# Two mixture-of-experts routing stages: counts by one scan, one-hot tables shared among three engines, scatter rows computed in the experts' block

## The chip, the cores and the metric

One NeuronCore of a Trainium2 chip runs the whole program. The metric is the time of one execution on the device, in microseconds (us). Five engines work side by side, each through its own queue of instructions, and meet only at semaphores: TensorE (PE, matrix products; PEld is its weight load), VectorE (DVE), ScalarE (ACT), GpSimd (POOL) and SyncE (SP, which here only issues DMAs).

## The reference, cut to what matters

Two decoder layers work on x of shape (4, 512, 128): 2048 tokens, which the kernel holds as 16 groups of 128 (`TILES` = 16, `P` = 128). Each layer ends in a mixture of 8 experts. The two mixtures are

```python
# layer 0: two experts for each token
logits = x @ router_w + router_b
topv, topi = jax.lax.top_k(logits, 2)
topw = softmax(topv)
h = (x @ W2[e] + b2[e]) * silu(x @ W1[e] + b1[e])     # for the experts e in topi
out = sum over k of topw[k] * (h @ W3[e] + b3[e])
...
# layer 1: one expert for each token
e = argmax(x @ Wg + bg)
out = gelu(x @ W1[e]) @ W2[e]
```

The reference computes every expert for every token and picks afterwards. The kernel first sorts the tokens by expert, so that each expert sees only its own.

## The kernel before, in words

The program runs a chain of stages, each a block of five instruction streams with a barrier at its end: a long convolution, a cross attention, a grouped attention, the first mixture (`mixture` called with the name m2x, two experts per token), a hyperbolic attention, a memory attention, and the second mixture (`mixture` with m1x, one expert per token, `direct`). The order on each engine is the order of the code; no scheduler moves anything. Semaphores are waited for by hand: a `Chain` counts DVE's own finished instructions, `ch.tick` adds one, `ch.join` waits for all so far, and `ch.link` does both, so that a linked instruction ends before the next begins while ticked neighbours overlap.

`mixture` has two blocks. The **routing block** (tiles named m2x_r_ and m1x_r_) decides where each token goes; the **experts' block** (m2x_e_, m1x_e_) fetches 128 tokens at a time by an indirect DMA of POOL, runs one expert on them, and scatters the rows by another indirect DMA. There are `NT` such tiles: 39 in m2x and 23 in m1x. A barrier stands between the two blocks.

In the routing block, nearly everything is one chain on DVE:

- In m2x PE makes the logits (L1404), DVE takes the best two (L1432 to L1438). In m1x the stage ahead has done this already. `hot` (L1442) is a one-hot of the chosen expert, 16 groups by 8 experts.
- Counts along the 16 groups: DVE copies `both` into `scan` (L1448, L1450), doubles four times with a copy and an add each (L1453, L1454), and subtracts (L1459).
- PE sums over the 128 partitions in three products (L1413 to L1415); the totals per expert come last (L1415).
- DVE turns totals into tiles per expert (L1468 to L1478), adds the start of each expert (L1479, `place`), and reads off each token's slot (L1481, L1482), its tile `tilef` and its position within it `posf` (L1484 to L1487).
- DVE builds a one-hot over tiles, `hot_tile` (L1490, 128x1248 in m2x: 32 columns by 39 tiles), one one-hot over positions for each of the `top * TILES` columns, `at_pos` (L1492, 32 times 128x128 in m2x and 16 times in m1x), and two coded copies of `hot_tile`, `at_tile` (L1495, L1496). A last `memset` tells PE that all is there (`marked`, L1498).
- PE multiplies them (L1419) and so inverts the map: `psi` holds, for each slot, the token that fills it.
- While PE works, DVE makes the experts' numbers `eid` (L1500 to L1504). Then it decodes `psi` into `source` (which row to fetch) and `target` (which row to write), L1507 to L1529.

ACT and POOL have almost nothing to do in this block. In the experts' block POOL loads 6 (m2x) or 8 (m1x) tiles ahead (`load`, L1595), then alternates loads and stores (`store`, L1602 and L1605); DVE copies each tile's last-layer weights (`pick`, L1708 to L1715) and finishes the hidden and output rows.

Of the kernel before, what the change touches and what calls it, by code (L numbers as in the profile page):

```python
# [17 lines left out]
BF16 = mybir.dt.bfloat16  # L18
# [1295 lines left out]
def mixture(nc, ex, tok, tokT, ident, act_func, residual, x, out=None):  # L1314
# [5 lines left out]
    with Stage(nc, name) as st:  # L1320
# [9 lines left out]

        with Stage(nc, name + "_r") as s:
            ones = s.sb("ones", [P, P])
            lg = ex.lg if direct else s.sb("lg", [P, TILES, EXPERTS])
# [43 lines left out]
            with s.block() as block:  # L1377
# [10 lines left out]

                @block.scalar
                def _(act):  # L1390
# [4 lines left out]
                    if biases is not None:  # L1395
                        act.wait_ge(bias_turned, 1)
                        act.activation(bias_cols[:, :, :], psB[:, :, :], ACT.Copy)

                @block.tensor
                def _(pe):  # L1400
# [17 lines left out]
                    for n in range(top * TILES):  # L1418
                        mm = pe.matmul(psi[:, 0:2 * NT], at_pos[:, n, :], at_tile[:, n, :, :].rearrange("p d t -> p (d t)"),  # L1419
                                       start=(n == 0), stop=(n == top * TILES - 1))  # L1420
# [3 lines left out]
                def _(dve):  # L1424
                    ch = Chain(dve, dve_done)
                    ch.tick(dve.memset(ones[:, :], 1.0))
                    dve.wait_ge(params, ex.PARAMS)
                    if not direct:
# [2051 lines left out]
```

## Time and profile before

| what | us |
|---|---|
| median of three timed runs | 1268.97 |
| lowest and highest of them | 1265.51, 1272.53 |
| the profiled execution, first to last instruction (its only time) | 1266.5 |
| routing block of m2x, from the logits' sum to the last DVE instruction | 436.55 to 463.88 |
| routing block of m1x, from its first to its last DVE instruction | 1180.86 to 1196.40 |

A row of the timeline gives the start of an instruction (or of a run of equal ones), the time it took, its engine, line and operation, the tile it writes, the tiles it reads, the shapes (partitions x elements, type), and in brackets how long the engine had been idle and what ended that.

### The profile page before, as it was taken

The numbers are of one execution on the slowest core, as the hardware profiler recorded it, in microseconds if no ns is written. First come the engines' busy times: TensorE is split into PE (matmuls) and PEld (weight loads), VectorE is DVE, ScalarE is ACT, GpSimd is POOL, SyncE is SP. The second block draws the span as 40 slices with busy tenths as digits, with TensorE's granted clock in tenths as the row PEclk, the third lists the DMA queues.
The fourth block names the chain that finished last, engine by engine and source line by source line (L and its number), as shares of the span: only waits on it lengthen the run. The fifth ranks groups of instructions, "written<-read, shape, count | busy, mean of one in ns | idle before, by whom it ended". The sixth has DMA issues, their size and how long they took to land. (4 is left out here: it accounts for less than half of the span.)

```text
span 1266.5 us, 16784 instructions
## 1 busy us (share of the span) xinstructions
PE 946.7 (75%) x5214; PEld 468.2 (37%) x5214; DVE 950.0 (75%) x2076; ACT 789.3 (62%) x1041; POOL 572.7 (45%) x510
## 2 busy tenths in 40 slices
PE   5886964699998529994668857798888769358295
PEld 2444341455554419994311011121111112037195
DVE  5676778688884467776879879899999998956522
ACT  4303656266666304441556999999999999953032
POOL 0003200022222026662258598887888888310166
PEclk9887986599999659997765566555556665667589
DMA  6000000231110127773161000001100000021163
GB/s 191 15 1 1 0 1 18 92 87 55 38 38 2 59 79 224 238 228 112 52 194 59 26 25 25 25 25 34 40 25 25 25 25 1 0 75 50 55 191 94
DMA packets 62776, 80.72 MB, mean 64 GB/s; under 512 B 15125, under 2 KB 40139, under 8 KB 62560
## 3 DMA queue, kind: packets, MB, share of 16 engines
q1 hardware_dynamic: 53616, 67.33, 17.9%
q0 software_dynamic: 4336, 9.19, 2.3%
q10 hardware_dynamic: 4736, 3.15, 0.8%
q8 instruction: 42, 0.69, 0.2%
q14 instruction: 46, 0.38, 0.1%
HBM read 64.54 MB, written 15.34 MB: 63 GB/s over the span
## 5 line engine op out<-in xcount | busy, mean ns | idle before, releaser
L2848 POOL TENSOR_TENSOR hb_t<-hb_t,hb_r 128x512 f32<-128x512 f32 x248 | 356.2, 1474 | 78.0 <-ACT hb_r L2643 52.2
L2861 DVE TENSOR_SCALAR hb_dpos<-hb_psR 128x1024 f32<-128x1024 f32 x128 | 155.7, 1217 | 20.4 <-PE hb_psR L2568 14.9
L2592 PE MATMUL hb_psO<-hb_t,ha_va 128*9 128x512 f32 x512 | 111.2, 967 | 67.6 <-ACT hb_t L2678 61.1
L2869 DVE SCALAR_TENSOR_TENSOR hb_t<-hb_psR,hb_dpos 128x1024 f32<-128x1024 f32 x128 | 155.1, 1211 | 0.0
L2577 PE MATMUL hb_psR<-ha_q,ha_k 20*128 20x512 bf16 x256 | 125.2, 588 | 31.9 <-DVE hb_dpos L2861 31.9
L2164 ACT ACTIVATE ga_att<-ga_psB 128x512 f32<-128x512 f32 (+3 forms) x256 | 100.8, 454 | 67.7 <-PE ga_psB L2090 47.8
L2568 PE MATMUL hb_psR<-ha_q,ha_k 78*128 78x512 bf16 x256 | 124.5, 588 | 9.6 <-DVE hb_t L2869 3.6
L2185 DVE TENSOR_REDUCE ga_nm<-ga_psA 128x1 f32<-128x128 f32 (+3 forms) x256 | 113.0, 484 | 21.9 <-PE ga_psA L2068 20.5
L2678 ACT ACTIVATE hb_t<-hb_t 128x4096 f32<-128x4096 f32 (+2 forms) x32 | 111.2, 3523 | 0.0
L2035 POOL TENSOR_SCALAR_AFFINE_SELECT ga_att<-ga_att 128x512 f32<-128x512 f32 x48 | 30.4, 634 | 134.0 <-ACT ga_att L2164 134.0
L2878 DVE SCALAR_TENSOR_TENSOR hb_r<-hb_t 128x1024 f32<-128x1024 f32 x52 | 86.5, 1664 | 2.8 <-POOL hb_t L2848 2.8
L1684 ACT ACTIVATE m2x_e_act_out<-m2x_e_psU,m2x_e_bias 128x128 f32<-128x128 f32 x156 | 44.5, 368 | 56.6 <-PE m2x_e_psU L1637 56.4
L2649 ACT ACTIVATE hb_r<-hb_t 128x4096 f32<-128x4096 f32 x19 | 68.5, 3605 | 12.0 <-DVE hb_t L2869 12.0
L1595 POOL DMA_INDIRECT m2x_e_xt<-m2x_tokens,m2x_source x39 | 38.0, 973 | 78.3 <-POOLq L1377 57.9
L2650 ACT ACTIVATE hb_t<-hb_t,ha_one 128x4096 f32<-128x4096 f32 x19 | 70.2, 3693 | 0.0
L2090 PE MATMUL ga_psB<-ga_q,ga_k 75*128 75x512 bf16 (+2 forms) x192 | 63.0, 342 | 7.0 <-ACT ga_att L2164 6.9
L2673 ACT ACTIVATE hb_t<-hb_t 128x4096 f32<-128x4096 f32 x19 | 68.2, 3604 | 0.0
L2568 PEld LDWEIGHTS hb_psR<-ha_q,ha_k 78*128 78x128 bf16 x256 | 19.6, 113 | 130.9 <-issue 65.2
L2067 PE MATMUL ga_psA<-ga_mask_bf,ga_ident_bf 128*128 128x128 bf16 x256 | 59.6, 235 | 8.8 <-PEq L987 7.7
L2577 PEld LDWEIGHTS hb_psR<-ha_q,ha_k 20*128 20x128 bf16 x256 | 15.8, 103 | 134.7 <-DVE hb_dpos L2861 110.8
L2068 PE MATMUL ga_psA<-ga_k,ga_q 72*128 72x128 bf16 x256 | 59.5, 234 | 0.0
L1724 DVE SCALAR_TENSOR_TENSOR m2x_e_hT<-m2x_e_psG,m2x_e_bias,m2x_e_act_out 128x128 f32<-128x128 f32 x156 | 43.9, 344 | 17.2 <-PE m2x_e_psG L1643 15.4
(488 smaller groups left out, 2069.3 us busy)
## 6 DMA issues: line engine op xcount, KB each, us to landing
m2x_e_w<-in_L_ffn_W_dram SPq DMA_DIRECT2D x78, 256.0 KB
m1x_e_w<-in_L_ffn_W_dram SPq DMA_DIRECT2D x23, 256.0 KB
ga_q<-qx SPq DMA_DIRECT2D x48, 96.0 KB
ha_q<-hqx SPq DMA_DIRECT2D x48, 96.0 KB
ha_k<-hkx SPq DMA_DIRECT2D x48, 96.0 KB
hy_fwd<-in_const_fwd_dram SPq DMA_DIRECT2D x1, 2048.0 KB
f_down<-in_L_ffn_W_dram ACTq DMA_DIRECT2D x4, 512.0 KB, 4.3
hsx<-hp_aparts SPq DMA_DIRECT2D x6, 288.0 KB
```

The source lines that it names most:

```text
L2164: act.activation(att[:, g % 2, c, i, P * c:SEQ], psB[:, m % 3, P * c:SEQ], ACT.Exp, scale=SCALE).then_inc(b_exp, 1)
L2185: dve.tensor_reduce(nm[:, g % 2, i, c:c + 1], psA[:, (16 * it + n) % 3, 0:P * c + P], AX.X, ALU.max, negate=True).then_inc(a_max, 1)
L2568: mm = pe.matmul(psR[:, dist_slot(n), i, :], k[0:ROWS, it % 2, i0 + i, P * c:P * c + P], q[0:ROWS, it % 2, i0 + i, :], start=True, stop=True)
L2577: mm = pe.matmul(psR[:, side_slot(n), i, :], k[SIDE:SIDE + SROWS, it % 2, i0 + i, P * c:P * c + P], q[SIDE:SIDE + SROWS, it % 2, i0 + i, : ...
L2592: mm = pe.matmul(psO[32 * i:32 * i + VW, :], va[:, CH * (it // G) + c, HPG * (it % G) + i, :], t[:, (2 * it + form) % T_QUADS, 2 * half + ...
L2649: act.activation(quad(r, it, form), quad(t, it, form), ACT.Sqrt)
L2650: act.activation(quad(t, it, form), quad(t, it, form), ACT.Sqrt, bias=one[:, 0:1]).then_inc(root_ready, 1)
L2678: act.activation(tt, tt, ACT.Exp, scale=-1.0 if by_product(it, form) else -2.0).then_inc(w_ready, 1)
L2848: half_sum = pool.tensor_tensor(tt, tt, rr, ALU.add)
L2861: dve.tensor_scalar(dpos[:, n % 2, :], psR[:, dist_slot(n), :, :].rearrange("p i t -> p (i t)"), 0.0, None, ALU.max).then_inc(dpos_ready, 1)
L2869: dve.scalar_tensor_tensor(out=unit(t, n), in0=psR[:, side_slot(n), :, :].rearrange("p i t -> p (i t)"), scalar=CAP, in1=dpos[:, n % 2, :] ...
L2878: dve.scalar_tensor_tensor(out=unit(r, n), in0=tt, scalar=1.0, in1=tt, op0=ALU.add, op1=ALU.mult).then_inc(m_ready, 1)
```

## The change

In both routing blocks:

- The tables `hot`, `both` and `place` are turned to experts by groups (128 x 8 x 16), so that the groups of one expert lie side by side. One `tensor_tensor_scan` with a table of zeros and ones, `resets`, that starts anew at each expert, takes the place of the copy, the four doublings and the subtraction. In m1x the one-hot is written straight into `both`.
- PE makes the totals first, into a PSUM bank of their own (`psn`), then the other two products with `less` (the triangle less one) in place of the triangle, which corrects for the scan including the token itself. DVE reads the totals from PSUM without a copy and needs no separate start per expert (`ends`). Two of the small rounding steps are fused into one.
- POOL now has instructions in the block: three tables at its start (`resets`, `less`, `ones`), and later the high halves of the codes, `at_tile[:, :, 0, :]` (two products in m2x, one in m1x).
- ACT makes a quarter of the `at_pos` one-hots (8 of 32 in m2x, 4 of 16 in m1x) as relu(1 - |count - position|), and the low halves of the codes. DVE makes the other three quarters.
- PE's products of L1419 wait for each one-hot by itself, in place of one signal for all.
- The decoding is shorter: `low` and `order` lead to `source`. What leads to `target` is moved into the experts' block, behind DVE's first `pick`, and POOL waits for it (`target_ready`) after its first 6 or 8 loads.
- The first mixture's softmax weights (`prob`) are made after the one-hots and no longer ahead of the counts.

The diff, cut to its core:

```diff
+                @block.gpsimd
+                def _(pool):
+                    pool.wait_ge(params, ex.PARAMS)
+                    pool.tensor_scalar(resets[:, :, :], over(count[:, 0:TILES], EXPERTS), 0.5, None, ALU.is_ge).then_inc(laid, 1)
+                    pool.tensor_scalar(less[:, :], tri[:, :], -1.0, None, ALU.add).then_inc(laid, 1)
+                    pool.memset(ones[:, :], 1.0).then_inc(laid, 1)
...
+                    pool.wait_ge(hot_ready, 1)
+                    for k in range(top):
...
+                        pool.tensor_tensor(at_tile[:, part, 0, :], hot_tile[:, part, :], high.to_broadcast([P, TILES, NT]), ALU.mult).then_inc(high_ready, 1)
                 @block.scalar
...
+                    act.wait_ge(laid, 3 + top)
+                    act.wait_ge(pos_ready, 1)
+                    for m in range(BY_ACT):
+                        n = BY_DVE + m
+                        act.activation(away[:, m, :], count[:, :], ACT.Abs, scale=-1.0, bias=posf[:, n // TILES, n % TILES:n % TILES + 1]).then_inc(away_ready, 1)
+                    act.wait_ge(hot_ready, 1)
+                    for k in range(top):
+                        part = slice(TILES * k, TILES * k + TILES)
+                        act.activation(at_tile[:, part, 1, :], hot_tile[:, part, :], ACT.Copy, scale=low_code[:, k:k + 1]).then_inc(low_ready, 1)
+                    act.wait_ge(away_ready, BY_ACT)
+                    act.activation(at_pos[:, BY_DVE:N, :], away[:, :, :], ACT.Relu, scale=-1.0, bias=ones[:, 0:1]).then_inc(act_pos_ready, 1)
                 @block.tensor
...
-                    pe.matmul(psc[:, 0:P], tri[:, :], both[:, :, :].rearrange("p g e -> p (g e)"), start=True, stop=False)
-                    pe.matmul(psc[:, 0:P], ones[:, :], scan[:, 1, :, :].rearrange("p g e -> p (g e)"), start=False, stop=True)
-                    pe.matmul(psc[:, P:P + EXPERTS], ones[:, :], scan[:, 0, TILES - 1, :], start=True, stop=True).then_inc(places, 1)
+                    pe.wait_ge(laid, 3)
+                    pe.wait_ge(marks_ready, 1)
+                    pe.matmul(psn[:, 0:EXPERTS], ones[:, :], incl[:, :, TILES - 1], start=True, stop=True).then_inc(counted, 1)
+                    pe.matmul(psc[:, 0:P], less[:, :], both[:, :, :].rearrange("p e g -> p (e g)"), start=True, stop=False)
+                    pe.matmul(psc[:, 0:P], ones[:, :], incl[:, :, :].rearrange("p e g -> p (e g)"), start=False, stop=True).then_inc(places, 1)
-                    pe.wait_ge(marked, 1)
+                    pe.wait_ge(high_ready, top)
+                    pe.wait_ge(low_ready, top)
+                    for n in range(N):
+                        if n < BY_DVE:
+                            pe.wait_ge(at_pos_ready, n + 1)
+                        else:
+                            pe.wait_ge(act_pos_ready, 1)
                 @block.vector
...
+                    dve.tensor_tensor_scan(out=incl[:, :, :].rearrange("p e g -> p (e g)"), data0=resets[:, :, :].rearrange("p e g -> p (e g)"),
+                                           data1=both[:, :, :].rearrange("p e g -> p (e g)"), initial=0.0, op0=ALU.mult, op1=ALU.add).then_inc(marks_ready, 1)
...
+                    ch.link(dve.tensor_copy(low[:, :], psi[:, NT:2 * NT]))
+                    ch.link(dve.scalar_tensor_tensor(out=order[:, :], in0=psi[:, 0:NT], scalar=-float(TILES), in1=low[:, :], op0=ALU.add, op1=ALU.add))
+                    if top == 2:
+                        ch.link(dve.tensor_scalar(beyond[:, :], order[:, :], TOKENS - 0.5, -float(TOKENS), ALU.is_gt, ALU.mult))
+                        ch.link(dve.scalar_tensor_tensor(out=source[:, :], in0=order[:, :], scalar=0.0, in1=beyond[:, :], op0=ALU.max, op1=ALU.add))
...
                     for t in range(XR):
                         load(t)
+                    pool.wait_ge(target_ready, 1)
...
                     pick(0)
+                    targets()
```

The first place at which instructions move is DVE in m2x's routing block, from the sum of the two one-hots (`both`) to the start of each expert's rows (`place`). Before, up to the subtraction:

```order
L1446 TENSOR_TENSOR m2x_r_both<-m2x_r_hot 128x128
L1450 COPY m2x_r_scan<-m2x_r_both 128x128
L1453 COPY m2x_r_scan<-m2x_r_scan 128x8
L1454 TENSOR_TENSOR m2x_r_scan<-m2x_r_scan 128x120
L1453 COPY m2x_r_scan<-m2x_r_scan 128x16
L1454 TENSOR_TENSOR m2x_r_scan<-m2x_r_scan 128x112
L1453 COPY m2x_r_scan<-m2x_r_scan 128x32
L1454 TENSOR_TENSOR m2x_r_scan<-m2x_r_scan 128x96
L1453 COPY m2x_r_scan<-m2x_r_scan 128x64
L1454 TENSOR_TENSOR m2x_r_scan<-m2x_r_scan 128x64
L1459 TENSOR_TENSOR m2x_r_scan<-m2x_r_scan,m2x_r_both 128x128
```

This is the copy, the four doublings of two rows each and the subtraction, behind which PE starts. DVE with the change, up to `place`:

```order
L1499 TENSOR_TENSOR m2x_r_both<-m2x_r_hot 128x128
L1501 SCALAR_TENSOR_TENSOR m2x_r_incl<-m2x_r_resets,m2x_r_both 128x128
L1506 TENSOR_SCALAR m2x_r_gap<-m2x_r_growth 128x16
L1508 SCALAR_TENSOR_TENSOR m2x_r_cmp<-f_count,m2x_r_psn 128x128
L1511 TENSOR_REDUCE m2x_r_tiles<-m2x_r_cmp 128x8
L1512 SCALAR_TENSOR_TENSOR m2x_r_ends<-m2x_r_one,m2x_r_tiles 128x8
L1514 SCALAR_TENSOR_TENSOR m2x_r_place<-m2x_r_ends,m2x_r_psc 128x128
```

Ten instructions between `both` and PE's work become one, and the totals (`cmp`, from PSUM `psn`) are read at once.

The second place is the building of the one-hot tables, in the same block. DVE before, from the one-hot over tiles to the experts' numbers:

```order
L1490 TENSOR_TENSOR m2x_r_hot_tile<-f_count,m2x_r_tilef 128x1248
L1492 TENSOR_SCALAR m2x_r_at_pos<-f_count,m2x_r_posf 128x128 x32
L1495 TENSOR_TENSOR m2x_r_at_tile<-m2x_r_hot_tile,f_code 128x32x39
L1496 TENSOR_SCALAR m2x_r_at_tile<-m2x_r_hot_tile,f_code 128x32x39
L1498 MEMSET m2x_r_small 128x1
L1500 TENSOR_TENSOR m2x_r_cmp<-f_count,m2x_r_small 1x312
L1502 TENSOR_REDUCE m2x_r_eidf<-m2x_r_cmp 1x39
L1503 TENSOR_SCALAR m2x_r_eidf<-m2x_r_eidf 1x39
L1504 CAST m2x_eid<-m2x_r_eidf 1x39
```

PE starts behind the `memset` of the fifth row. DVE with the change, up to the first row that reads PE's answer:

```order
L1529 TENSOR_TENSOR m2x_r_hot_tile<-f_count,m2x_r_tilef 128x1248
L1532 TENSOR_SCALAR m2x_r_at_pos<-f_count,m2x_r_posf 128x128 x24
L1533 TENSOR_TENSOR m2x_r_cmp<-f_count,m2x_r_ends 1x312
L1535 TENSOR_REDUCE m2x_r_eidf<-m2x_r_cmp 1x39
L1536 TENSOR_SCALAR m2x_eid<-m2x_r_eidf 1x39
L1538 RECIPROCAL m2x_prob<-m2x_r_gap 128x16
L1539 TENSOR_TENSOR m2x_prob<-m2x_prob,m2x_r_growth 128x16
L1541 COPY m2x_low<-m2x_r_psi 128x39
```

Eight of the 32 one-hots, both coded copies and the `memset` are gone from DVE, and the two `prob` rows have come in. POOL with the change, from the start of the block to its last instruction there (before, it had none in it):

```order
L1411 TENSOR_SCALAR m2x_r_resets<-f_count 128x128
L1412 TENSOR_SCALAR m2x_r_less<-f_tri 128x128
L1413 MEMSET m2x_r_ones 128x128
L1415 TENSOR_SCALAR m2x_r_low_code<-f_code 128x1 x2
L1421 TENSOR_TENSOR m2x_r_at_tile<-m2x_r_hot_tile,f_code 128x16x39 x2
```

The last row, two products, is the half of the codes that DVE made at L1495. ACT with the change (before, it had the first two of these rows):

```order
L1427 ACTIVATE m2x_r_growth<-m2x_r_gap 128x16
L1431 ACTIVATE m2x_bias_cols<-m2x_r_psB 128x64
L1436 ACTIVATE m2x_r_away<-f_count,m2x_r_posf 128x128 x8
L1440 ACTIVATE m2x_r_at_tile<-m2x_r_hot_tile,m2x_r_low_code 128x16x39 x2
L1442 ACTIVATE m2x_r_at_pos<-m2x_r_away,m2x_r_ones 128x1024
```

The last three rows are the eight one-hots (in two steps, `away` and `at_pos`) and the codes of L1496 that DVE made before.

## Rows read from the trace of the kernel before

**Rows 1.** Windows of both routing blocks: PE, PEld, DVE, ACT, POOL busy; clock, DMA, GB/s.

```profile
436.55:463.88 27.33, 3.94 (x40) 3.54 (x39) 23.84 (x136) 0.33 (x2) 0.00 (x0) 0.50 0.00 0
1180.86:1196.40 15.54, 2.21 (x22) 2.02 (x22) 12.82 (x66) 0.00 (x0) 0.00 (x0) 0.50 0.00 1
```

**Rows 2.** Timeline of m2x's routing, DVE and PE, from the first copy to `place`.

```profile
441.57 0.23 DVE L1450 COPY m2x_r_scan<-m2x_r_both 128x128 f32<-128x128 f32 x1
...
443.69 0.80 PE L1413 MATMUL m2x_r_psc<-m2x_r_both,f_tri 128*128 128x128 f32 x2 [6.91 <-DVE m2x_r_scan L1459]
...
445.26 0.17 DVE L1468 COPY m2x_r_small<-m2x_r_psc 128x8 f32<-128x8 f32 x1 [1.03 <-PE m2x_r_psc L1415]
...
446.13 0.17 DVE L1476 TENSOR_TENSOR_SCAN m2x_r_small<-m2x_r_small 128x8 f32<-128x8 f32 x1
...
446.74 0.29 DVE L1479 TENSOR_TENSOR m2x_r_place<-m2x_r_psc,m2x_r_small 128x128 f32<-128x128 f32 x1
```

**Rows 3.** Timeline of m2x's routing, from the positions to the first fetch of tokens.

```profile
449.01 0.19 DVE L1487 SCALAR_TENSOR_TENSOR m2x_r_posf<-m2x_r_tilef,m2x_r_slotf 128x32 f32<-128x32 f32 x1
449.23 1.46 DVE L1490 TENSOR_TENSOR m2x_r_hot_tile<-f_count,m2x_r_tilef 128x1248 f32<-128x1248 f32 x1
450.61 6.35 DVE L1492 TENSOR_SCALAR m2x_r_at_pos<-f_count,m2x_r_posf 128x128 bf16<-128x128 f32 x32
...
459.28 0.47 DVE L1500 TENSOR_TENSOR m2x_r_cmp<-f_count,m2x_r_small 1x312 f32<-1x312 f32 x1
...
459.42 2.26 PE L1419 MATMUL m2x_r_psi<-m2x_r_at_tile,m2x_r_at_pos 128*128 128x78 bf16 x32 [14.27 <-DVE m2x_r_small L1498]
...
461.78 0.20 DVE L1507 COPY m2x_r_later<-m2x_r_psi 128x39 f32<-128x39 f32 x1 [1.13 <-PE m2x_r_psi L1419]
...
463.70 0.18 DVE L1529 CAST m2x_source<-m2x_r_repeat 128x39 uint32<-128x39 f32 x1
465.13 1.18 POOL L1595 DMA_INDIRECT m2x_e_xt<-m2x_tokens,m2x_source  x1 [57.89 <-POOLq L1377]
```

**Rows 4.** Timeline of m1x's routing, DVE, from the totals' comparison to its end.

```profile
1185.57 0.29 DVE L1472 SCALAR_TENSOR_TENSOR m1x_r_cmp<-m_count,m1x_r_small 128x128 f32<-128x128 f32 x1
...
1188.43 0.18 DVE L1487 SCALAR_TENSOR_TENSOR m1x_r_posf<-m1x_r_tilef,m1x_r_slotf 128x16 f32<-128x16 f32 x1
...
1189.09 3.22 DVE L1492 TENSOR_SCALAR m1x_r_at_pos<-m_count,m1x_r_posf 128x128 bf16<-128x128 f32 x16
...
1194.38 0.18 DVE L1507 COPY m1x_r_later<-m1x_r_psi 128x23 f32<-128x23 f32 x1
...
1196.23 0.17 DVE L1529 CAST m1x_source<-m1x_r_repeat 128x23 uint32<-128x23 f32 x1
```

**Rows 5.** Timeline in the hyperbolic attention, DVE and POOL, where both work in SBUF.

```profile
626.29 1.23 DVE L2970 TENSOR_TENSOR hp_arest<-hp_alpha,hp_aparts 128x1024 f32<-128x1024 f32 x1
...
626.85 1.67 POOL L2802 TENSOR_TENSOR hp_parts<-hp_rest,hp_parts 128x512 bf16<-128x512 f32 x1 [3.04 <-ACT hp_parts L2715]
627.43 1.38 DVE L2971 TENSOR_SCALAR hp_apart<-hp_norm 128x512 bf16<-128x512 f32 x1
...
628.73 0.41 DVE L2972 TENSOR_SCALAR hp_apart<-hp_norm 128x512 bf16<-128x512 f32 x1
```

**Rows 6.** One line's instructions, POOL: min/median/max ns.

```profile
L2802 POOL TENSOR_TENSOR hp_parts<-hp_rest,hp_parts x8: 1149/1158/1671, 617.8 to 639.8; 128x512 bf16<-128x512 f32 x8
```

**Rows 7.** Groups by line and form, POOL: busy us in all, mean ns of one.

```profile
L2838 POOL TENSOR_TENSOR hp_aparts<-hp_arest,hp_aparts 128x1024 bf16<-128x1024 f32 x1 | 2.1, 2127 | 1.2 <-ACT hp_aparts L2737 1.2
...
L2828 POOL TENSOR_SCALAR hp_apart<-hp_norm 128x512 bf16<-128x512 f32 x1 | 1.9, 1947 | 0.1
...
L2040 POOL TENSOR_SCALAR all_xn<-all_x,ga_rstd,ga_shift 128x128 f32<-128x128 f32 x16 | 7.2, 448 | 0.0
```

**Rows 8.** Groups by line and form, ACT: busy us in all, mean ns of one.

```profile
L2164 ACT ACTIVATE ga_att<-ga_psB 128x512 f32<-128x512 f32 x64 | 33.4, 603 | 28.7 <-PE ga_psB L2090 28.6
```

**Rows 9.** Timeline of m2x's experts: DVE's first wait for PE.

```profile
476.98 0.35 DVE L1724 SCALAR_TENSOR_TENSOR m2x_e_hT<-m2x_e_psG,m2x_e_bias,m2x_e_act_out 128x128 f32<-128x128 f32 x1 [9.86 <-PE m2x_e_psG L1643]
```

More of the change, by code:

```diff
@@ L1489, in _ @@
-                    flat = tilef[:, :, :].rearrange("p k (g a) -> p (k g) a", a=1)
-                    ch.tick(dve.tensor_tensor(hot_tile[:, :, :], over(count[:, 0:NT], top * TILES), flat.to_broadcast([P, top * TILES, NT]), ALU.is_equal))
-                    for n in range(top * TILES):
-                        ch.tick(dve.tensor_scalar(at_pos[:, n, :], count[:, :], posf[:, n // TILES, n % TILES:n % TILES + 1], None, ALU.is_equal))
-                    ch.join()
-                    high = ex.code[:, 0:top * TILES].rearrange("p (n a) -> p n a", a=1)
@@ L1523, in _ @@
[L1523 to L1529 removed]
+                    dve.wait_ge(counted, 1)
@@ new lines, in _ @@
+                    dve.wait_ge(places, 1)
+                    ch.link(dve.scalar_tensor_tensor(out=place[:, :, :], in0=ends[:, 0:EXPERTS].rearrange("p (e a) -> p e a", a=1).to_broadcast([P, EXPERTS, TILES]),
+                                                     scalar=float(P), in1=psc[:, 0:P].rearrange("p (e g) -> p e g", e=EXPERTS), op0=ALU.mult, op1=ALU.add))
+                    for k in range(top):
+                        one_hot = both if top == 1 else hot[:, k, :, :]
+                        ch.tick(dve.tensor_tensor(hot[:, k, :, :], one_hot[:, :, :], place[:, :, :], ALU.mult))
@@ new lines, in _ @@
+                    ch.join()
+                    for k in range(top):
+                        ch.tick(dve.tensor_reduce(slotf[:, k, :], hot[:, k, :, :].rearrange("p e g -> p g e"), AX.X, ALU.add))
+                    ch.join()
+                    ch.link(dve.tensor_scalar(tilef[:, :, :], slotf[:, :, :], 1.0 / P, -(P - 1) / (2.0 * P), ALU.mult, ALU.add))
+                    ch.link(dve.tensor_scalar(tilef[:, :, :], tilef[:, :, :], MAGIC, -MAGIC, ALU.add, ALU.add))
+                    dve.scalar_tensor_tensor(out=posf[:, :, :], in0=tilef[:, :, :], scalar=-float(P), in1=slotf[:, :, :],
+                                             op0=ALU.mult, op1=ALU.add).then_inc(pos_ready, 1)
@@ new lines, in _ @@
+                    flat = tilef[:, :, :].rearrange("p k (g a) -> p (k g) a", a=1)
+                    dve.tensor_tensor(hot_tile[:, :, :], over(count[:, 0:NT], N), flat.to_broadcast([P, N, NT]), ALU.is_equal).then_inc(hot_ready, 1)
+                    dve.wait_ge(pos_ready, 1)
+                    for n in range(BY_DVE):
+                        dve.tensor_scalar(at_pos[:, n, :], count[:, :], posf[:, n // TILES, n % TILES:n % TILES + 1], None, ALU.is_equal).then_inc(at_pos_ready, 1)
+                    ch.link(dve.tensor_tensor(cmp2[:, :, :], count[0:1, 0:NT].rearrange("p (t a) -> p t a", a=1).to_broadcast([1, NT, EXPERTS]),
+                                              over(ends[0:1, 1:EXPERTS + 1], NT), ALU.is_ge))
```

155 lines of the change are left out of this document (69 added, 86 removed).

## The prediction

> **What bounds the kernel now.** I read the windows of the two routing blocks first, then their timelines, then rows elsewhere that price what is new. In the windows [rows 1] the reader is to see one busy engine: in m2x's block DVE works 23.84 of 27.33 us, in m1x's 12.82 of 15.54; POOL does nothing, ACT 0.33 and 0, DMA moves nothing, and the granted clock stands at its lower level, 0.50, throughout. So these 43 us are one chain on DVE with short stays on PE, and what leaves the chain leaves the kernel's time: nothing else is under way there, and POOL fetches tokens 1.25 us after the last DVE row ends [rows 3].
>
> **The sum, block m2x.** All steps are on DVE's path; I take each from start to start.
>
> (a) Counting. From the first copy to PE's start is 2.12 us, 441.57 to 443.69 [rows 2]. Left is one scan over 128x128, and about 0.05 to PE. No row has a scan of that size. The nearest by size is an operation of two 128x128 tables, 0.29 us (446.74); the nearest by kind is the scan of 8 elements at 0.17 (446.13), the time of the 8-element copy at 445.26, so a scan is not dear by itself. I take 0.29; the upper end is 1.0, were each element to need some 5 ns more, which 8 elements would show as only 0.04. Gain 1.78.
> The Trainium skill (Vector Engine (DVE) Microarchitecture Reference, section on uOp transitions) says that this scan puts an empty step behind an element, so that its feedback is ready. By that the scan is an estimated 0.43 us, and the gain is smaller by 0.14 in each block.
>
> (b) Totals first. PE's three products run from 443.69 to DVE's read at 445.26, 0.52 each. The comparison needs only the first of them now and reads PSUM directly, so it starts at 0.52; then 0.33, 0.32 and 0.2 on DVE (0.29 and 0.17 as in these rows, with up to 0.04 to the next) end at 1.37, before the third product at 1.57. So `place` waits for PE, 1.57 after PE's start instead of 3.05 (446.74). Gain 1.48.
>
> (c) `place` to `posf` took 2.27 us (446.74 to 449.01). Two multiplications overlap now, two reductions too (0.53 for a pair instead of 0.65), and one of three rounding steps (0.21) is gone: 1.81. Gain 0.46.
>
> (d) Positions to PE's answer: 449.01 to 461.78, 12.77 us [rows 3]. With the change `at_pos` starts 1.48 us after `posf` (1.60 less a join). DVE makes 24 one-hots at 6.35 / 32 = 0.198 us: 4.76. Both coded copies, 2.3 us between `at_pos` and 459.28, leave DVE. The experts' numbers, hidden under PE so far, and the two `prob` rows come behind: two of 0.5 as at 459.28, three small ones 0.5 together, 1.5. PE multiplies as one-hots arrive and has left, after DVE's last one, only ACT's eight, 8 x 2.26 / 32 = 0.6 us, under that 1.5. So 7.74 us if nothing disturbs DVE.
>
> But POOL's two products (128x624 each) come just as DVE starts its one-hots, and both work in SBUF. [Rows 5] show what happens then: POOL's product came at 626.85, during a DVE product, and lasted 1.67 us where its kind takes 1.16 [rows 6]: it waited. DVE's next `tensor_scalar` (float32 to bfloat16 in SBUF, as `at_pos` is) then took 1.38 where its twin took 0.41: it waited until POOL was done. The two don't overlap, and the one that waits gets the next turn. POOL needs 2127 / 1024 = 2.08 ns per element [rows 7], so 1.3 us for 624 and with its start some 1.37; DVE's twin lost 0.97 behind the 1.09 us that POOL had left. I charge 1.2 per product, 2.4 together; the ends are 0 (the small one-hots slip past) and 2.8 (nothing overlaps). 7.74 + 2.4 = 10.14. Gain 2.63.
>
> ACT's share is covered: at 603 ns for 512 elements [rows 8] and no more than that for a 128-wide one-hot, eight of those, two of 624 and one of 1024 are at most 7.5 us, over before DVE's 24th one-hot at 8.64. Were that cover gone, PE would start late by what is left.
>
> (e) Decoding, 461.78 to 463.88, is 2.1 us in 13 rows; four linked rows of about 0.22 remain, 0.9. Gain 1.20. What leads to `target` moves behind the first `pick`: some 0.7 us (1.0 in m1x), on an engine that then idles 9.86 us for PE [rows 9]. POOL waits for it only after six loads of over 1 us each (the first 1.18, [rows 3]). Cost nothing; if DVE were late there, POOL's later loads and all stores stood behind the wait.
>
> m2x: 1.78 + 1.48 + 0.46 + 2.63 + 1.20 = 7.55.
>
> **Block m1x.** The block is short, so POOL's new tables are not covered here. From DVE's start at 1180.86 [rows 1]: 0.28 for small rows, then DVE's one-hot and scan (0.29 each) and POOL's two `tensor_scalar` tables (0.45 each, [rows 7]) must take turns as above, with gaps 1.75 in all; PE starts at about 1182.65 and the comparison at 1183.2 instead of 1185.57 [rows 4]. Gain 2.37 (2.85 if nothing takes turns). To `posf` 2.86 us become 2.45, by (b) and (c) without a second choice: 0.41. Then 5.95 us (1188.43 to 1194.38): 0.56 to the first one-hot, 12 x 0.20, the numbers 0.83, so 3.79, and 0.72 behind POOL's one product of 368: 4.51, gain 1.44. Decoding 2.02 (1194.38 to 1196.40) becomes 0.64: 1.38. m1x: 5.60.
>
> **Sum:** 7.55 + 5.60 = 13.15 us. The profiled span of 1266.5 becomes 1253.3; the median shown is 2.5 above that span, so I forecast 1268.97 - 13.15 = **1255.8**.
>
> **The rivals.**
> - *No turns.* DVE's one-hots are 128 wide, the rows that waited 512. If they don't exclude POOL, 2.4 + 0.72 + 0.48 = 3.6 more is gained: 1252.2. For it: no row shows a one-hot beside POOL. Against it: the same kind of operation in [rows 5].
> - *POOL is starved.* If 24 one-hots back to back leave POOL no turn, its products start at 6.24, end at 9.1, and PE runs all 32 products after that (2.26): 11.5 instead of 10.14 in m2x, 0.34 lost in m1x: 11.45 us gained, 1257.5. Against it: POOL got its turn in [rows 5] ahead of a queued DVE row. The Trainium skill (SBUF — State Buffer, Who interferes with whom) has it that whichever of the two starts first keeps the shared ports for its whole instruction. By that rule POOL waits for one one-hot alone, which speaks for the forecast against this rival; [rows 5] agree.
> - *POOL's product is dear, and the kernel slower.* Its second factor is one value repeated along the innermost axis, and no row has such a product. As POOL shuts DVE out, each ns per element above 2.08 costs (1248 + 368) ns, 1.6 us. The gain is gone at 10 ns per element and the kernel 0.5% slower at 14 (1275). The dearest POOL arithmetic in the rows is 1947 / 512 = 3.8 ns ([rows 7]), which gives 1258.6. Between 6 and 14 ns nothing measurable would change.
>
> **How the numbers follow.** A measurement of this kernel tells from no change what exceeds about 0.5%, 6.3 us. Forecast 0.55, no turns 0.17, starvation 0.15, a dear product with no visible change 0.06, with a slower kernel 0.03; 0.04 for gains eaten otherwise, half of it within 0.5%. That gives faster 0.89, same 0.08, slower 0.03. The first three cases lie between 1252.2 and 1257.5; the dear end of the scan (1.4 in both blocks), the ends of the port's price, and half of the runs' own spread (1265.51 to 1272.53, so 3.5) make the range 1250.5 to 1261.
>
> **What would show it.** Right: m2x's block 7 to 8 us shorter; PE's first product of the counts 0.3 to 0.5 behind the scan's start; one or two of the `at_pos` rows over 1 us long while POOL multiplies; m1x's first PE product held by POOL or by a stretched scan. No turns: 24 `at_pos` rows in 4.8 us beside POOL. Starvation: POOL's products last from the first to the last `at_pos`. Dear product: POOL rows of over 4 us. It is wrong if the experts' blocks grow by what the routing blocks lose, or if the time is above 1261.

## The result and the profile after

The change takes 1255.62 us (median of 4 runs, 1252.61 to 1256.51), the kernel before beside it 1268.32 (4 runs, 1265.51 to 1272.53). The ratio is 0.9895, with a 95% interval of 0.9876 to 0.9914. The profiled span falls from 1266.5 to 1254.5 us. The forecast was 1255.8, in a range of 1250.5 to 1261.

The windows of both routing blocks after the change; columns as in [rows 1].

```profile
437.01:456.81 19.80, 6.77 (x40) 4.38 (x40) 18.15 (x101) 5.22 (x13) 2.43 (x2) 0.50 0.00 0
1174.64:1183.99 9.35, 3.44 (x22) 2.48 (x22) 7.80 (x33) 2.38 (x6) 2.16 (x5) 0.50 0.01 3
```

Against [rows 1], 27.33 us have become 19.80 and 15.54 have become 9.35: 7.53 and 6.19 us less, 13.72 together. DVE's work there fell by 5.69 and 5.02 us; POOL and ACT, idle or nearly so before, work 2.43 and 5.22 us in m2x. The granted clock is 0.50 as before, the lower of its two levels (1.2 GHz).

The timeline of m2x's block after the change, all engines, from the scan to the last DVE row; it answers to [rows 2, 3]. The scan is the instruction that the order of the change lists as `SCALAR_TENSOR_TENSOR` at L1501.

```profile
442.03 0.42 DVE L1501 TENSOR_TENSOR_SCAN m2x_r_incl<-m2x_r_resets,m2x_r_both 128x128 f32<-128x128 f32 x1
...
442.60 0.57 PE L1459 MATMUL m2x_r_psn<-m2x_r_incl,m2x_r_ones 128*128 128x8 f32 x2 [5.28 <-DVE m2x_r_incl L1501]
...
443.29 0.29 DVE L1508 SCALAR_TENSOR_TENSOR m2x_r_cmp<-f_count,m2x_r_psn 128x128 f32<-128x128 f32 x1 [0.77 <-PE m2x_r_psn L1459]
...
444.34 0.29 DVE L1514 SCALAR_TENSOR_TENSOR m2x_r_place<-m2x_r_ends,m2x_r_psc 128x128 f32<-128x128 f32 x1 [0.23 <-PE m2x_r_psc L1461]
...
445.19 0.64 DVE L1521 TENSOR_REDUCE m2x_r_slotf<-m2x_r_hot 128x16 f32<-128x128 f32 x2
...
446.29 0.19 DVE L1526 SCALAR_TENSOR_TENSOR m2x_r_posf<-m2x_r_tilef,m2x_r_slotf 128x32 f32<-128x32 f32 x1
...
447.77 6.79 DVE L1532 TENSOR_SCALAR m2x_r_at_pos<-f_count,m2x_r_posf 128x128 bf16<-128x128 f32 x24
447.94 2.43 POOL L1421 TENSOR_TENSOR m2x_r_at_tile<-m2x_r_hot_tile,f_code 128x624 bf16<-128x624 f32 x2 [16.17 <-DVE m2x_r_hot_tile L1529]
...
450.35 1.13 ACT L1442 ACTIVATE m2x_r_at_pos<-m2x_r_away,m2x_r_ones 128x1024 bf16<-128x1024 f32 x1
450.54 4.84 PE L1470 MATMUL m2x_r_psi<-m2x_r_at_tile,m2x_r_at_pos 128*128 128x78 bf16 x32 [6.32 <-DVE m2x_r_at_pos L1532]
454.48 0.47 DVE L1533 TENSOR_TENSOR m2x_r_cmp<-f_count,m2x_r_ends 1x312 f32<-1x312 f32 x1
...
455.93 0.19 DVE L1541 COPY m2x_low<-m2x_r_psi 128x39 f32<-128x39 f32 x1
...
456.61 0.20 DVE L1545 SCALAR_TENSOR_TENSOR m2x_source<-m2x_order,m2x_r_beyond 128x39 uint32<-128x39 f32 x1
```

The scan, 0.42 us, is all that is left of the counting; PE starts 0.57 behind its start, where [rows 2] have 2.12 from the first copy. DVE's 24 one-hots take 6.79 us, more than the 32 in [rows 3] (6.35), though they are fewer. (Below, a run of one-hots is measured from its first start to the start of the row behind it, here 447.77 to 454.48, 6.71 us.) Where that goes is seen in single rows. The same timeline in windows so narrow that neighbouring one-hots stand apart:

```profile
447.77 0.28 DVE L1532 TENSOR_SCALAR m2x_r_at_pos<-f_count,m2x_r_posf 128x128 bf16<-128x128 f32 x1
447.96 1.29 DVE L1532 TENSOR_SCALAR m2x_r_at_pos<-f_count,m2x_r_posf 128x128 bf16<-128x128 f32 x1
449.18 1.27 DVE L1532 TENSOR_SCALAR m2x_r_at_pos<-f_count,m2x_r_posf 128x128 bf16<-128x128 f32 x1
450.37 0.27 DVE L1532 TENSOR_SCALAR m2x_r_at_pos<-f_count,m2x_r_posf 128x128 bf16<-128x128 f32 x1
```

The first one-hot is quick, the next two last 1.29 and 1.27 us, and from 450.37 on, when POOL's two products (447.94 to 450.37) are over, each takes 0.27 again. While POOL does one product, DVE gets through one one-hot.

The timeline of m1x's block after the change, DVE, POOL and PE; it answers to [rows 4].

```profile
1174.61 0.53 POOL L1411 TENSOR_SCALAR m1x_r_resets<-m_count 128x128 f32<-128x128 f32 x1 [8.37 <-POOLq L118]
...
1174.96 0.29 DVE L1495 TENSOR_TENSOR m1x_r_both<-m1x_r_ixf,m_count 128x128 f32<-128x128 f32 x1
1175.11 0.54 POOL L1412 TENSOR_SCALAR m1x_r_less<-m_tri 128x128 f32<-128x128 f32 x1
1175.29 0.42 DVE L1501 TENSOR_TENSOR_SCAN m1x_r_incl<-m1x_r_resets,m1x_r_both 128x128 f32<-128x128 f32 x1
...
1175.60 0.19 POOL L1413 MEMSET m1x_r_ones<- 128x128 f32 x1
1175.90 0.56 PE L1459 MATMUL m1x_r_psn<-m1x_r_incl,m1x_r_ones 128*128 128x8 f32 x2 [4.19 <-POOL m1x_r_ones L1413]
1176.50 0.29 DVE L1508 SCALAR_TENSOR_TENSOR m1x_r_cmp<-m_count,m1x_r_psn 128x128 f32<-128x128 f32 x1 [0.79 <-PE m1x_r_psn L1459]
...
1179.10 0.18 DVE L1526 SCALAR_TENSOR_TENSOR m1x_r_posf<-m1x_r_tilef,m1x_r_slotf 128x16 f32<-128x16 f32 x1
...
1179.64 3.01 DVE L1532 TENSOR_SCALAR m1x_r_at_pos<-m_count,m1x_r_posf 128x128 bf16<-128x128 f32 x12
...
1183.40 0.16 DVE L1541 COPY m1x_low<-m1x_r_psi 128x23 f32<-128x23 f32 x1
...
1183.81 0.18 DVE L1547 TENSOR_SCALAR m1x_source<-m1x_order 128x23 uint32<-128x23 f32 x1
```

POOL's tables (0.53 and 0.54) and DVE's one-hot and scan (0.29 and 0.42) lie side by side here, neither longer than alone (m2x's tables, made long before they are needed, took 0.55 and 0.53). PE's first product waits for POOL's `ones`, the third table, and not for the scan.

The blocks lost 13.72 us and this profile's span 12.0. The other 1.7 is in the upstream start of m2x's block (436.55 to 437.01), and in the experts' blocks: from POOL's first fetch to the next stage's first weight load 143.6 us before and 144.3 after, from m1x's first fetch to the end of the span 68.9 and 69.3. That is spread between runs: over this profile and the nine below in which `target` is made in the experts' block, these lengths run from 142.7 to 144.3 and from 67.9 to 70.4, with means of 143.6 and 68.9, those of before.

### The profile page after: what moved, and what is told of

Read it like the earlier page. It is cut to its first block and busy times, and to the rows that moved or that the text cites. A ratio compares the mean times of both kernels' runs of the same rounds, so it can differ in the third digit from the quotient of the medians.

```text
span 1254.5 us, 16763 instructions
## 1 busy us (share of the span) xinstructions
PE 953.4 (76%) x5214; PEld 471.2 (38%) x5214; DVE 941.5 (75%) x2017; ACT 796.4 (63%) x1058; POOL 580.0 (46%) x522
## 5 line engine op out<-in xcount | busy, mean ns | idle before, releaser
L2100 PE MATMUL ga_psA<-ga_k,ga_q 72*128 72x128 bf16 (+2 forms) x192 | 56.7, 295 | 0.0
```

## The experiments

Theory: POOL's products and DVE's one-hots both need SBUF, the memory on the chip that holds these tables, and take turns; this costs the block some 2 us in m2x and 0.6 in m1x. Rivals: the long rows come from ACT, which reads `count` at the same time, or the row by row start of PE is what holds DVE. A second question is what the moved `target` rows are worth, a third why m1x's tables took no turns. All but the last two kernels were run once, with a profile; their single times (1254.4 to 1258.5) differ by less than runs of one kernel do (7 us for the kernel before), so the verdicts come from stretches of the routing blocks: in two profiles of the change, `posf` to the read of PE's answer is 9.64 us both times in m2x, and 4.30 both times in m1x.

**Codes on DVE.** DVE makes the high codes itself, ahead of its one-hots; POOL has none.

```diff
-                    pool.wait_ge(hot_ready, 1)
...
-                        pool.tensor_tensor(at_tile[:, part, 0, :], hot_tile[:, part, :], high.to_broadcast([P, TILES, NT]), ALU.mult).then_inc(high_ready, 1)
...
+                        dve.tensor_tensor(at_tile[:, part, 0, :], hot_tile[:, part, :], high.to_broadcast([P, TILES, NT]), ALU.mult).then_inc(high_ready, 1)
```

> POOL's products (the high halves of the codes) are made by DVE ahead of its one-hots; ACT's work stays. Theory, turns: POOL's products and DVE's one-hots exclude each other in SBUF. Then the 24 one-hots of m2x fall from 6.71 us to 24 x 0.198 = 4.75 and the 12 of m1x from 2.94 to 2.4, and DVE pays 1.4 (m2x) and 0.45 (m1x) for the products: from posf to DVE's read of PE's answer 9.64 becomes 9.1 in m2x, 4.30 becomes 4.2 in m1x. Rival, ACT: the one-hots are slow because ACT reads the same table; then they stay at 6.7 and 2.9, and the stretch grows to 11.0 and 4.75. Rival, start-up: the first one-hots are slow by themselves, the same numbers as for ACT.

The one-hots of this kernel, one tile's instructions (min/median/max ns, first to last start):

```profile
L1532 DVE TENSOR_SCALAR m2x_r_at_pos<-f_count,m2x_r_posf x24: 273/274/277, 451.4 to 455.9; 128x128 bf16<-128x128 f32 x24
```

None is long now (277 ns at most). The 24 take 4.70 us, 0.196 from start to start (6.71 in all in the change), and m1x's 12 take 2.35 (2.94), so the turns cost 2.01 and 0.59. PE still starts row by row on them, so that rival falls; ACT's reads of `count` are over here before the one-hots begin, and the kernel after next decides on them. `posf` to the read is 9.21 and 4.29 us: DVE's own products bring its first one-hot 1.57 and 0.58 us later, less than or as much as the turns cost, so handing them to POOL was worth -0.43 us in m2x and nothing in m1x.

**Codes twice.** POOL makes its products a second time, into a table that nothing reads.

```diff
+                    for k in range(top):
+                        part = slice(TILES * k, TILES * k + TILES)
+                        pool.tensor_tensor(again[:, part, :], hot_tile[:, part, :], high.to_broadcast([P, TILES, NT]), ALU.mult).then_inc(pool_done, 1)
```

> POOL makes its products twice, the second time into a tile that nobody reads, after it has told PE of the first. Turns: two more long one-hots in m2x (6.71 becomes 8.7 us) and one more in m1x (2.94 becomes 3.5), and each block is longer by that, 2.0 and 0.6 us. If POOL gave way to DVE, or if the long one-hots have another cause: 6.7 and 2.9 as before, and no longer block.

The timeline of this kernel, m2x's one-hots:

```profile
447.96 8.78 DVE L1536 TENSOR_SCALAR m2x_r_at_pos<-f_count,m2x_r_posf 128x128 bf16<-128x128 f32 x24
```

The one-hots take 8.71 and 3.51 us (to the start of the row behind them), `posf` to the read 11.63 and 4.87: 2.0 us more for two more products in m2x, 0.57 for one in m1x. Twice the products cost twice the charge, in both blocks.

**One-hots all on DVE.** ACT makes none.

```diff
-            BY_ACT = N // 4
+            BY_ACT = 0
```

> DVE makes all 32 and 16 one-hots; ACT makes only its half of the codes. Turns: the stretch stays, so m2x's one-hots take 32 x 0.198 + 1.95 = 8.3 us and m1x's 16 x 0.198 + 0.56 = 3.75, and posf to the read of PE's answer is 9.64 + 1.6 = 11.2 and 4.30 + 0.8 = 5.1. Rival, ACT: without ACT's reads the stretch goes, 6.35 and 3.2 us of one-hots, 9.3 and 4.6 for the whole.

The timeline of this kernel, m2x's one-hots:

```profile
446.58 8.35 DVE L1525 TENSOR_SCALAR m2x_r_at_pos<-f_count,m2x_r_posf 128x128 bf16<-128x128 f32 x32
```

The 32 take 8.27 us: 32 x 0.196 is 6.27, and the other 2.0 is still there though ACT no longer reads `count`, so the first rival falls. ACT still makes its half of the codes here, but in the kernel with the codes on DVE it did so beside the one-hots too (from 451.43 on), and none was long. `posf` to the read is 11.21 and 5.08, so ACT's quarter is worth 1.57 and 0.78 us.

**Targets ahead.** The rows that lead to `target` stand again in the routing block, behind `source`, with DVE's end of block behind them.

```diff
+                    ch.link(dve.tensor_scalar(spare[:, :], count[:, 0:NT], float(P), ex.code[:, last:last + 1], ALU.mult, ALU.add))
...
-                    pool.wait_ge(target_ready, 1)
...
-                    targets()
```

> The scatter rows are computed at the end of the routing block again, with the new formulas. Theory, free: behind the first pick they cost nothing, so here the routing blocks are longer by 0.65 (m2x) and 1.0 us (m1x) and the experts' blocks are as long as with the change (144.3 us from the first fetch of tokens to the next stage's first product, 69.3 to the end). Rival: they delay POOL's fetches in the experts' block, which was 0.8 and 0.4 us longer with the change than before (143.6, 68.9); then those blocks fall back to the old lengths.

The timeline of this kernel, DVE's last row of m2x's routing and POOL's first fetch:

```profile
457.02 0.20 DVE L1557 SCALAR_TENSOR_TENSOR m2x_target<-m2x_order,m2x_spare 128x39 uint32<-128x39 f32 x1
...
458.26 1.19 POOL L1625 DMA_INDIRECT m2x_e_xt<-m2x_tokens,m2x_source  x1 [8.22 <-POOLq L1396]
```

From the logits' sum to the first fetch it is 21.58 us, against 21.06 in the change; in m1x, from DVE's first row, 11.31 against 10.52. The move is worth 0.52 and 0.79 us, less than expected: DVE ends 0.74 and 0.99 later, but POOL's fetch comes only 0.52 and 0.79 later. The experts' blocks are 144.0 and 67.5 us long. The first lies within the spread above, the second 0.4 us below its lowest length, so by lengths alone a small cost in m1x is not excluded. The rows of the change speak against it: the moved rows end at 459.80 and 1186.67, and after DVE's next copies of weights it waits long for PE.

```profile
469.18 1.13 DVE L1745 SCALAR_TENSOR_TENSOR m2x_e_hT<-m2x_e_psG,m2x_e_bias,m2x_e_act_out 128x128 f32<-128x128 f32 x4 [8.16 <-PE m2x_e_psG L1664]
...
1198.60 0.29 DVE L1756 TENSOR_TENSOR m1x_e_yo<-m1x_e_psY,m1x_e_xt 128x128 f32<-128x128 f32 x1 [10.20 <-PE m1x_e_psY L1673]
```

**One-hots from PSUM.** If the turns are about SBUF, one-hots that read `count` from PSUM, the memory that takes PE's products, shouldn't wait.

```diff
+            psk = s.ps("psk", [P, 512])
...
+                    ch.tick(dve.tensor_copy(psk[:, 0:P], count[:, :]))
...
-                        dve.tensor_scalar(at_pos[:, n, :], count[:, :], posf[:, n // TILES, n % TILES:n % TILES + 1], None, ALU.is_equal).then_inc(at_pos_ready, 1)
+                        dve.tensor_scalar(at_pos[:, n, :], psk[:, 0:P], posf[:, n // TILES, n % TILES:n % TILES + 1], None, ALU.is_equal).then_inc(at_pos_ready, 1)
```

> DVE copies the table that its one-hots compare with into PSUM at the start of the block and reads it from there; POOL's products stay beside them. Theory, two ports: a tensor_scalar on SBUF holds the port that POOL needs, one that reads PSUM doesn't. Then no one-hot lasts a microsecond, 24 take some 4.8 to 6.0 us in m2x (0.20 to 0.25 each) and 12 take 2.4 to 3.0 in m1x. Rival, any DVE operation that writes SBUF takes turns with POOL's products: two one-hots of 1.3 us in m2x, one of 0.86 in m1x, as with the change, and 6.7 us or more for the 24.

One-hots and POOL's products of this kernel, by tile:

```profile
L1534 DVE TENSOR_SCALAR m2x_r_at_pos<-m2x_r_psk,m2x_r_posf x24: 342/343/345, 447.2 to 453.2; 128x128 bf16<-128x128 f32 x24
...
L1422 POOL TENSOR_TENSOR m2x_r_at_tile<-m2x_r_hot_tile,f_code x2: 1237/1237/1237, 447.4 to 448.6; 128x624 bf16<-128x624 f32 x2
```

No one-hot is long beside POOL's products, which stay at 1237 ns. From PSUM each costs more (343 ns, 0.258 from start to start instead of 0.196), and still the 24 take 6.20 instead of 6.71 us and m2x's read comes at 9.13. In m1x, with one product, it doesn't pay: 12 take 3.10 instead of 2.94. These one-hots still write SBUF, so a write alone does not bring turns; whether it is where they read or their slower pace that lets POOL by was not separated.

**Two-input tables.** In m1x's start the forecast had turns and there were none. POOL's tables have one table as input, its products two. Here `less` is made from two.

```diff
-                    pool.tensor_scalar(less[:, :], tri[:, :], -1.0, None, ALU.add).then_inc(laid, 1)
...
+                    pool.wait_ge(laid, 2)
+                    pool.tensor_tensor(less[:, :], tri[:, :], ones[:, :], ALU.subtract).then_inc(laid, 1)
```

> POOL makes the table less as a difference of two tables, behind ones, instead of adding -1 to one table. In m2x DVE is idle then, which gives the product's own time (about 0.4 us); in m1x it meets DVE's scan, which reads two tables (0.42 us). Theory, by inputs: a POOL operation with one input passes beside a DVE operation of two tables, as resets and less did with the change, but one with two inputs waits for it; then less lasts some 0.3 us longer in m1x than in m2x, and PE starts the counts later by as much, at 1.5 us behind the block's first row instead of 1.26. Rival: only DVE's one-table tensor_scalar shuts POOL out; then less lasts the same in both blocks and the scan stays at 0.42.

The timeline of m1x's start in this kernel, DVE, POOL and PE:

```profile
1174.12 0.42 DVE L1502 TENSOR_TENSOR_SCAN m1x_r_incl<-m1x_r_resets,m1x_r_both 128x128 f32<-128x128 f32 x1
1174.20 0.58 POOL L1414 TENSOR_TENSOR m1x_r_less<-m_tri,m1x_r_ones 128x128 f32<-128x128 f32 x1
...
1174.89 0.57 PE L1460 MATMUL m1x_r_psn<-m1x_r_incl,m1x_r_ones 128*128 128x8 f32 x2 [4.35 <-POOL m1x_r_less L1414]
```

`less` takes 0.58 beside the scan, where it takes 0.46 in m2x, far ahead of DVE's scan; the scan, which was first, keeps its 0.42. That is less than expected, and PE starts 1.42 us behind the block's first row (1.26 in the change, 1.5 expected). `less` ends 0.24 behind the scan's end (1174.54). A product's 1238 ns for 624 elements and 811 for 368 are 1.67 ns per element and 0.2 to start with, so the 128 elements alone need 0.21: a `less` that starts up beside the scan and does its elements behind it would end so. This fits turns, but 0.12 us is little to build on, and so two more kernels follow.

**One-input operations beside one-hots.** As codes twice, with the second pair a `tensor_scalar`.

```diff
+                        pool.tensor_scalar(again[:, part, :], hot_tile[:, part, :], 2.0, None, ALU.mult).then_inc(pool_done, 1)
```

> POOL's two coded products are followed by two copies of the same 128x624 pieces times 2 into a table that nothing reads: operations with one table as input, where e2 had a second pair of products with two. If any operation of POOL that reads SBUF shuts out DVE's one-hots (one input, float32 to bfloat16), DVE's 24 take as long as in e2 or, as a one-input operation of POOL may be longer or shorter than a product, some 8 to 10.5 us (6.71 in the changed kernel), with four long rows instead of two. If only POOL's operations with two tables do, as the undisturbed tables in m1x's start would suggest, they take 6.7 with two long rows, and the extra rows of POOL run beside one-hots of 0.273.

POOL's row and single one-hots of this kernel, in narrow windows of the timeline:

```profile
450.22 3.55 POOL L1425 TENSOR_SCALAR m2x_r_again<-m2x_r_hot_tile 128x624 bf16<-128x624 f32 x2
450.25 0.75 DVE L1536 TENSOR_SCALAR m2x_r_at_pos<-f_count,m2x_r_posf 128x128 bf16<-128x128 f32 x1
450.93 0.47 DVE L1536 TENSOR_SCALAR m2x_r_at_pos<-f_count,m2x_r_posf 128x128 bf16<-128x128 f32 x2
...
451.31 0.77 DVE L1536 TENSOR_SCALAR m2x_r_at_pos<-f_count,m2x_r_posf 128x128 bf16<-128x128 f32 x1
451.31 0.83 DVE L1536 TENSOR_SCALAR m2x_r_at_pos<-f_count,m2x_r_posf 128x128 bf16<-128x128 f32 x2
```

Neither theory holds as it was put. Altogether the 24 take 8.32, which is in the range of the first; but 1.6 us are lost to 3.55 us of POOL's work (450.22 to 453.77), where products cost 2.0 in 2.43. Beside each of the two operations a one-hot of 0.71 to 0.75 us comes at the start, two of 0.27 follow, and at the end two overlapping ones are long together: 0.77 and 0.63 in the first (the last row above has both; the second starts at 451.51), 0.75 and 0.62 in the second. So a one-input operation of POOL shuts DVE out at its start and at its end, by 0.35 to 0.47 us each time, and lets it work between. That is 0.81 us for 624 elements; m1x's one such operation, of 368, costs 0.39 (3.33 instead of 2.94). By these two sizes an estimate for 128 elements is close to nothing.

**One-hots with two inputs.** DVE's one-hots as `tensor_tensor`.

```diff
-                        dve.tensor_scalar(at_pos[:, n, :], count[:, :], posf[:, n // TILES, n % TILES:n % TILES + 1], None, ALU.is_equal).then_inc(at_pos_ready, 1)
+                        dve.tensor_tensor(at_pos[:, n, :], count[:, :], posf[:, n // TILES, n % TILES:n % TILES + 1].to_broadcast([P, P]), ALU.is_equal).then_inc(at_pos_ready, 1)
```

> DVE's one-hots are made by tensor_tensor, count against the position repeated along the row, so with two inputs in SBUF and by the kind of operation that ran undisturbed beside POOL's tables in m1x's start (0.29 at 128x128). One of them is estimated at 0.29 to 0.32 us from start to start. If an operation of DVE with two tables in SBUF also shuts POOL out and is shut out by it, as [rows 5] have it where POOL's product waited through a DVE product, the 24 take 7.0 to 7.7 and some 2 more for POOL's products, 9.0 to 9.7, with long rows. If it is the one-input form that takes POOL's way, they take 7.0 to 7.7, none long, and POOL's products stay at 1.238. The rest of the block is as in the change.

The one-hots by tile, and POOL's products:

```profile
L1532 DVE TENSOR_TENSOR m2x_r_at_pos<-f_count,m2x_r_posf x24: 277/284/1349, 447.4 to 454.2; 128x128 bf16<-128x128 f32 x24
...
L1421 POOL TENSOR_TENSOR m2x_r_at_tile<-m2x_r_hot_tile,f_code x2: 1237/1262/1286, 447.6 to 448.8; 128x624 bf16<-128x624 f32 x2
```

The long rows are there (1.35 and 1.32 us, the second and third), so DVE's two-input form takes turns with POOL's product as well. The expected total was too high, for one of them needs 0.20 from start to start and not 0.29 (its 284 ns overlap with the next); the 24 take 6.94. So POOL's operation with two tables takes turns with either form of DVE that reads SBUF. In m1x's start DVE's one-hot and scan have two inputs as well, and POOL's side differs: one input, but also 128 elements in place of 624, and float32 written in place of bfloat16. The 128x128 tables there cost DVE no more than the 0.15 us by which the CAST beside `resets` grew (0.11 before, 0.26 after), which agrees with the estimate for 128 elements above; which of the differences decides was not measured by itself.

**The three edits that help, together.** One-hots from PSUM in m2x, three eighths of the one-hots on ACT, and `prob` made in DVE's wait for PE's first product; and the change again beside it, five rounds each.

```diff
-            BY_ACT = N // 4
+            BY_ACT = 3 * N // 8
...
+                    numbers = count[:, :]
+                    if top == 2:
+                        numbers = psk[:, 0:P]
+                        ch.tick(dve.tensor_copy(numbers, count[:, :]))
...
+                        ch.link(dve.reciprocal(prob[:, 0, :], gap[:, :]))
...
-                        dve.tensor_scalar(at_pos[:, n, :], count[:, :], posf[:, n // TILES, n % TILES:n % TILES + 1], None, ALU.is_equal).then_inc(at_pos_ready, 1)
+                        dve.tensor_scalar(at_pos[:, n, :], numbers, posf[:, n // TILES, n % TILES:n % TILES + 1], None, ALU.is_equal).then_inc(at_pos_ready, 1)
```

> The changed kernel with three edits: in m2x's block DVE reads the row of numbers for its one-hots from PSUM (as in e5), ACT makes 12 and 6 of the one-hots instead of 8 and 4, and the two rows of prob are made in DVE's wait for PE's first product instead of behind its one-hots. By the theory that POOL's products and DVE's one-hots from PSUM don't meet: m2x from posf to the read of PE's answer is 1.48 to the first one-hot, 20 x 0.258 = 5.17 for the one-hots, 1.10 for the experts' numbers, so 7.75 us (9.64 in the changed kernel, 9.13 in e5). m1x keeps its table in SBUF: two one-hots of some 0.2 us fewer, 3.9 instead of 4.30. The blocks are together 2.3 us shorter than in the changed kernel, the time 1253.3 where that is 1255.6. Rival: ACT is the bound then: its 12 one-hots (0.293 each), two codes (0.71 each) and one ReLU over 1536 (some 1.6) end 6.8 us behind posf, and if they take longer beside more work of the others, PE's last twelve products and the read come as late as ACT does, 8.3 or more.

> The change as it is, beside e7 and the kernel before, for an interval. By both theories 0.989 to 0.991 of the kernel before, some 1255.6; posf to the read 9.64 and 4.30 as in its first profile, as these stretches of the routing blocks have not moved from run to run by more than 0.01.

The timeline of the combined kernel, DVE, ACT and PE in m2x, and PE's end in m1x:

```profile
449.49 5.25 DVE L1540 TENSOR_SCALAR m2x_r_at_pos<-m2x_r_psk,m2x_r_posf 128x128 bf16<-128x128 f32 x20
...
453.24 1.56 ACT L1444 ACTIVATE m2x_r_at_pos<-m2x_r_away,m2x_r_ones 128x1536 bf16<-128x1536 f32 x1
453.43 2.40 PE L1472 MATMUL m2x_r_psi<-m2x_r_at_tile,m2x_r_at_pos 128*128 128x78 bf16 x32 [7.49 <-ACT m2x_r_at_tile L1442]
...
455.86 0.20 DVE L1546 COPY m2x_low<-m2x_r_psi 128x39 f32<-128x39 f32 x1
...
1182.16 0.41 PE L1472 MATMUL m1x_r_psi<-m1x_r_at_tile,m1x_r_at_pos 128*128 128x46 bf16 x6 [0.23 <-ACT m1x_r_at_pos L1444]
```

m2x's read comes 7.85 us behind `posf`, near the 7.75 expected, and its block is 18.02 us long, 1.78 shorter than the change's. In m1x the rival came true: PE waits 0.23 us for ACT's last row, and the read comes at 4.26, hardly earlier than 4.30. The times don't tell the two apart: 1254.83 us, ratio 0.9888 (0.9866 to 0.9910), and for the change again 1253.96, 0.9898 (0.9880 to 0.9917). A gain of 1.8 us is 0.14%, less than either interval is wide.

## Why the prediction was right, and where its steps were off

The bound was right: what left DVE's chain left the kernel's time. By the stretches of the sum:

| step | gain forecast | gain measured |
|---|---|---|
| m2x (a) counting, to PE's start | 1.78 | 1.55 |
| m2x (b) totals first, to `place` | 1.48 | 1.31 |
| m2x (c) `place` to `posf` | 0.46 | 0.32 |
| m2x (d) `posf` to PE's answer | 2.63 | 3.13 |
| m2x (e) decoding | 1.20 | 1.22 |
| m1x to the comparison | 2.37 | 2.85 |
| m1x to `posf` | 0.41 | 0.26 |
| m1x to PE's answer | 1.44 | 1.65 |
| m1x decoding | 1.38 | 1.43 |
| sum | 13.15 | 13.72 |

- (a) The scan was mis-sized: 0.42 us, not 0.29. The scan of 8 elements (0.17 at 443.94) hid it: (424 - 175) / 120 is 2.1 ns per further element. The other 0.10 is the way to PE, which starts 0.15 behind the scan's end and not 0.05. So one of the signs named for a right forecast did not come: PE starts 0.57 behind the scan's start, not 0.3 to 0.5. The Trainium skill (Vector Engine (DVE) Microarchitecture Reference, section on uOp transitions) has this scan put an empty step behind an element, and the estimate from it was 0.43 us; the row agrees (0.42).
- (b) `place` waits for PE, as forecast (0.23 us idle at 444.34), 1.74 behind PE's start instead of 1.57.
- (c) The pair of reductions takes 0.64 us instead of 0.53, and m1x's single one 0.37. They read experts by groups across the layout now, with a stride; that this is the reason was not tested.
- (d) The mechanism was right and the charge too high: turns cost 2.0 us in m2x, not 2.4, as POOL's product is quicker (1.238 us, not 1.37) and one one-hot passes in each. The start of `at_pos` (1.48 behind `posf`) and DVE's rows behind the one-hots (1.45, forecast 1.5) were as worked out. ACT, forecast to end within 7.5 us of `posf`, ended at 5.19, so its cover held.
- m1x's turns at the start are the step that failed. 0.48 us was charged on the word of [rows 5], in which POOL's operation had two tables; its one-input tables took no such turns, and the gain was the 2.85 named for that case. That PE was held by POOL there, as one of the signs has it, came of the third table, `ones`, and not of turns. That it is 2.85 to the hundredth is luck, as the scan there took 0.42 us and not the 0.29 of that sum.
- Moving `target` cost nothing in the experts' blocks that rows or lengths show, as forecast: DVE idles 8.16 and 10.20 us for PE behind it. What it saved ahead of the fetch is 0.52 and 0.79 us.

Of the rivals, the starved POOL fell (its first product began 0.17 us behind DVE's first one-hot), and so did the dear product (2.0 ns per element in all). "No turns" fell in m2x and in m1x's products, and held only for m1x's tables. Errors of -0.54 in (a) to (c) and +0.52 in (d) and (e) cancelled in m2x to 0.02 us; those of m1x, +0.59, did not. The blocks gave 13.72 us and not 13.15, while the medians fell by 12.70, from 1268.32 and not from the 1268.97 that the forecast began with. That 1255.8 and 1255.62 agree so closely is luck: runs of one kernel lie up to 7 us apart. The total alone could not have told these steps apart; single rows did.

## What to carry to other kernels

Before a table's making is handed from DVE to POOL, look at what DVE does in SBUF just then: here each product of POOL (624 elements) kept DVE from its own work for about 1 us, and DVE makes the same product in 0.8. Work went to ACT without that price (a quarter of the one-hots, worth 1.57 us), and beside two products of POOL it paid to let DVE read PSUM; beside one it did not. And read a run of equal rows by min, median and max, since two long rows among 24 leave the median as it was.

## What the hardware showed that was not expected

- POOL's operations differ in how they share SBUF with DVE: one with two tables holds DVE's one-hot until it is over (1.29 and 1.27 us for rows of 0.27), one with a single table holds it at its start and its end only (rows of 0.62 to 0.77, with rows of 0.27 between). The Trainium skill (SBUF — State Buffer, Who interferes with whom) has the first to start keep the shared ports for its whole instruction; the two-table rows agree, the one-table rows do not, and there the measurement decides.
- A DVE one-hot that reads PSUM is slower alone (0.258 us from start to start, 0.196 from SBUF), and 24 of them beside two products of POOL are still faster in the end (6.20 us against 6.71).
- `tensor_tensor` with a value repeated along the row makes a 128x128 one-hot in 0.20 us from start to start, as quick as `tensor_scalar` with its scalar per partition.
